# A fused convolution-attention layer on one core: how TensorE's tanh sums are ordered among its other work

## The diff under test

Four edits in the planner and its stages; the instructions, their sizes and their waits are the same, only the orders in which the engines go through them, and what follows from them (semaphore counts, bank choices), are laid out anew. The planner now counts 0.09 us on TensorE for each switch between tanh sums and anything else, and counts no gap between a stage and one behind it on the same engine (0.03 us before). In the plan, the first tanh sum of a block waits for all accumulations of the block before, not its own piece alone, and the context products have rank 3 instead of 1 (the tanh sums have 2).

```diff
-        in_bank = {}
+        in_bank, turned = {}, False
...
+            if e == "PE" and (key[0] == "TR") != turned:
+                turned = not turned
+                span += 0.09
             clock[e] = at + span
...
-                ready[y] = max(ready[y], end + (self.HOP if y[0] != e else 0.03))
+                ready[y] = max(ready[y], end + (self.HOP if y[0] != e else 0.0))
...
                 behind = [prior_t, prior_tr]
-                if g == 0 and x.before[t] is not None:
-                    behind.append(("DVE", "C", x.before[t], t))
+                if g == 0 and t == x.ts[0]:
+                    behind += [("DVE", "C", x.before[u], u) for u in x.ts if x.before[u] is not None]
                 prior_tr = put("PE", "TR", (R, t), 0.03 + 0.86 * w, behind, 2)
...
-        put("PE", "C", (n, t), 0.05 + 0.86 * w, done, 1)
+        put("PE", "C", (n, t), 0.05 + 0.86 * w, done, 3)
```

## What the kernel has to compute

```python
# layer 0, per image: x is [4, 128, 64, 64], HW = 4096
e1, e2, asm = conv1x1(gn(x), w1), conv1x1(gn(x), w2), conv1x1(gn(x), wa)   # 64, 64 and 128 channels, PReLU
score = softmax(einsum('nci,ncj->nij', e1, e2), axis=2)                     # 4096 x 4096 per image
x = x + einsum('nij,ncj->nci', score, asm)
# layer 1, tokens t [4, 4096, 128], A = 16
f, g = ln(t) @ W1[:128], ln(t) @ W1[128:]
th = tanh(f[:, :, None, :] + g[:, None, :, :] + b1)                         # every query-key pair, 16 values
e = exp(einsum('bija,a->bij', th, w2[:, 0]) + b2[0]) * strict_lower_triangle
t = t + einsum('bij,bjh->bih', e / (sum(e, -1) + 1e-10), ln(t))
# then an expert layer: gate softmax over tokens, top 8 per expert, two matmuls with gelu, scatter-add
```

## Baseline

| | before |
|---|---|
| median of three runs | 6187.79 us (6170.6 to 6203.92) |
| the profiled execution | 6179.02 us, span 6177.2 us |
| PE busy | 5525.7 us (89%) |
| ACT busy | 4999.0 us (81%) |
| DVE, POOL busy | 2151.3 us, 2015.0 us |
| PE matmuls of the tanh sums (L896) | 18432 in 2324.9 us |
| PE waiting for the tanh (L836) | 328.7 us |
| ACT waiting: QK (L924) / PV (L934) / TR before a tanh (L896) / TR before exp_scores (L896) | 344.5 / 112.9 / 229.3 / 107.9 us |
| chain of waits | PE 69%, issue 13%, ACT 10%, DVE 6% |
| granted TensorE clock, mean | 0.947 |

### Its profile

One profiled execution on the slowest core, in us unless ns is written; L12 is line 12 of the kernel. 1 busy time (PEld: TensorE's weight loads), 2 busy tenths in 40 slices (PEclk: granted clock), 3 DMA queues, 4 the chain that ended last, 5 costly groups with the idle time before them and its releaser, 6 DMA issues.

```text
span 6177.2 us, 73459 instructions
## 1 busy us (share of the span) xinstructions
PE 5525.7 (89%) x29478; PEld 1611.1 (26%) x29588; DVE 2151.3 (35%) x3588; ACT 4999.0 (81%) x4234; POOL 2015.0 (33%) x1644
## 2 busy tenths in 40 slices
PE   6999988999999978999999988999999986766756
PEld 2233222222223222222223232222223231111122
DVE  8521137641212257641212257641212161000232
ACT  0127889999888889999888879999888889999930
POOL 0265431124454511124454511125455521111100
PEclk8999999999999989999999979999999998889966
DMA  0000000000000010000000010000000010000037
GB/s 24 1 14 7 8 28 4 1 1 4 11 8 14 8 44 4 1 1 4 11 8 14 9 30 18 1 1 4 8 11 14 8 33 6 1 1 1 11 139 235
DMA packets 31282, 115.99 MB, mean 19 GB/s; under 512 B 4512, under 2 KB 5088, under 8 KB 25632
## 3 DMA queue, kind: packets, MB, share of 16 engines
q1 hardware_dynamic: 30944, 111.30, 5.4%
HBM read 81.60 MB, written 29.49 MB: 18 GB/s over the span
## 4 chain that ended last, share of the span: by engine, by line
PE 69%; issue 13%; ACT 10%; DVE 6%; POOL 2%; DMA 1%; SPq 0%; POOLq 0%; ACTq 0%; DVEq 0%
PE ps L896 24%; PE ps L934 15%; PE ps L920 8%; ACT tanh_slots L836 8%; PE ps L907 6%; PE ps L1012 6%; DVE row_max_parts L1293 3%; PE ps L924 3%; POOL context_and_exp_sums L789 2%; PE ps L974 1%; PE ps L1108 1%; ACT exp_scores L848 1%; PE ps L1053 1%; PE ps L951 1%; DMA eo_scratch<-asm_tokens 1%
## 5 line engine op out<-in xcount | busy, mean ns | idle before, releaser
L836 ACT ACTIVATE tanh_slots<-query_part,key_part 128x2048 f32<-128x2048 f32 (+41 forms) x3072 | 4180.5, 1431 | 233.8 <-PE ps L896 229.3
L896 PE MATMUL ps<-tanh_slots,packed 128*32 128x512 f32 (+2 forms) x18432 | 2324.9, 593 | 356.1 <-ACT tanh_slots L836 328.7
L789 POOL TENSOR_TENSOR context_and_exp_sums<-context_and_exp_sums,exp_scores 128x512 f32<-128x512 f32 (+3 forms) x544 | 648.3, 1196 | 2072.8 <-ACT exp_scores L848 1573.0
L934 PE MATMUL ps<-_tokens_second_and_probs,asm_tokens 128*128 128x512 f32 x2048 | 1015.1, 619 | 1.8 <-DVE tmp_low L1149 1.8
L802 POOL TENSOR_TENSOR conv_prob_sums<-conv_prob_sums,_tokens_second_and_probs 128x512 f32<-128x512 f32 x480 | 612.7, 1276 | 1155.3 <-ACT _tokens_second_and_probs L857 1154.1
L857 ACT ACTIVATE _tokens_second_and_probs<-ps 128x1024 f32<-128x1024 f32 x512 | 519.5, 1015 | 518.5 <-PE ps L924 344.5
L896 PEld LDWEIGHTS ps<-tanh_slots,packed 128*32 128x32 f32 x18432 | 419.3, 112 | 1660.3 <-ACT tanh_slots L836 921.9
L1143 DVE TENSOR_TENSOR context_and_exp_sums<-context_and_exp_sums,ps 128x512 f32<-128x512 f32 (+3 forms) x544 | 345.2, 637 | 1241.1 <-PE ps L907 1239.9
L1293 DVE TENSOR_REDUCE row_max_parts<-ps 128x1 f32<-128x512 f32 x1024 | 653.2, 684 | 300.8 <-PE ps L1012 300.8
L804 POOL TENSOR_TENSOR conv_prob_sums<-conv_prob_sums,_tokens_second_and_probs 128x512 f32<-128x512 f32 x480 | 616.9, 1285 | 37.6
L920 PE MATMUL ps<-e_twice,e_and_minus_max 64*128 64x512 f32 x2048 | 580.4, 644 | 13.7 <-DMA e_and_minus_max<-minus_max_pieces 13.7
(11 more groups left out here) (146 smaller groups left out, 2573.3 us busy)
## 6 DMA issues: line engine op xcount, KB each, us to landing
tanh_slots<-in_wg SPq DMA_DIRECT2D x12, 2048.0 KB, 10.6
y_scratch<-residual_chunks SPq DMA_DIRECT2D x64, 256.0 KB, 2.0
residual_chunks<-y_scratch SPq DMA_DIRECT2D x64, 256.0 KB, 2.8
residual_chunks<-in_x SPq DMA_DIRECT2D x32, 256.0 KB, 2.7
query_part<-in_x SPq DMA_DIRECT2D x4, 1024.0 KB, 5.1
normed_tokens_first<-in_x SPq DMA_DIRECT2D x4, 1024.0 KB, 7.1
p_scratch<-e_twice SPq DMA_DIRECT2D x4, 1024.0 KB, 6.7
query_part<-in_wg SPq DMA_DIRECT2D x2, 2048.0 KB, 13.5
```

Of the source, the lines that this page charges most:

```text
L789: pool.tensor_tensor(dst, dst, src, ALU.add).then_inc(s_ds, 1)
L836: nc.scalar.activation(S[:, 4 * (R % 2) + k, q:SUP], F[:, SUP * blk.s + q:SUP * blk.s + SUP], ACT.Tanh, bias=keypart(blk.b, kg, kg + 1)).t ...
L896: last = mm(PS[32 * k:32 * k + 32, t, off:CHUNK], w2k[:, g, :], S[:, 4 * (R % 2) + k, CHUNK * t + off:CHUNK * t + CHUNK], start=(g == 0), ...
L934: last = mm(PVB, VT[:, 2 * p + u, :], PROB[:, P % 2, u, :], start=(p == 0 and u == 0), stop=(p == PPC - 1 and u == 1))
```

## Measured

Run time went down by 1.3%.

The changed kernel takes 6107.41 us (median of four, 6104.15 to 6109.12) against 6195.85 us for the kernel before beside it. The ratio is 0.9869, 95% interval 0.9844 to 0.9894. The forecast was 6015 us.

A forecast was written before the change was run, and what follows sets the result against it. TensorE was taken to bound the kernel where tanh sums and convolution run together; 300 us of switches saved there, capped by ScalarE to about 170 us, gave 6015 us, with 5890 to 6140 us holding it 8 times in 10.

The forecast's parts named there:

- TensorE bounds most of the kernel, and joining the tanh sums frees it: Where tanh sums and convolution attention run together, TensorE is the limit: busy 628 of 630 us from 1370 to 2000 us.
- What one separated sum costs, forecast 0.14 + 0.18, some 0.3 us: TensorE time lost per tanh sum set apart, 0.14 on the sum and 0.18 on the wide product beside it.
- about 1000 pairs of switches: 300 us: On TensorE, of 2304 sums an estimated 1500 stand alone; whole rounds remove about 1000 switch pairs, 300 us.
- Only TensorE's busy time would change, its idle time would not: On TensorE, the forecast's sum counted 300 us of busy time saved, cut to about 170, with no term for idle time.
- ScalarE would cap the gain at 93 to 94% busy: In TensorE-bound stretches, ScalarE, busy some 90% between 500 and 5000 us, limits the shrinking to about 170 us.
- The other side, ScalarE standing before the convolution's exponentials and late keys, 6250 us: Longer sum runs delay QK and PV; ScalarE's 344.5 us QK wait grows by half, about 6250 us; slower had chance 0.11.
- The first sum's longer wait: In the last tanh part, bound by ScalarE, a block's first sum waits for all four accumulations, perhaps losing a few us.

## Afterwards

### Why the prediction was half right

**TensorE bounds most of the kernel, and joining the tanh sums frees it: right.** The prediction had TensorE as the limit where tanh sums and convolution run together. A planner in the program lays out every engine's order; its 0.03 us gap after each stage let another stage step in after nearly every sum. With that gap set to zero and nothing else changed the kernel took 6008.6 us, 2.8% less than before; with it put back into the changed kernel it took 6196.2 us, the time before. In the changed kernel the sums stand in 613 unbroken runs on TensorE instead of 1784.

**What one separated sum costs, forecast 0.14 + 0.18, some 0.3 us: twice too much.** The prediction took 0.14 us on the side of the sum and 0.18 us on that of the wide product, and about 1000 pairs of switches: 300 us. TensorE's busy time fell by 171 us (some 190 with the records that the trace before lacks) for 1171 runs fewer, 0.15 to 0.16 us each. That is no fixed price: with the 0.09 us that the plan counts per switch taken out, the runs are as many and TensorE is busy another 32 us less. The 0.14 us on the side of the sum was right: counted from start to next start the sums take 160 us less, 0.136 us for each run. The 0.18 us on the wide side was read from context products with another context product beside them, and counted for every neighbour. The context products did gain 55 us. But most neighbours are the convolution's score products (QK) and value products (PV), and these gained nothing and 8 us. A value product between two sums, in the timeline of TensorE before:
```profile
1613.63 1.98 PE L934 MATMUL ps<-_tokens_second_and_probs,asm_tokens 128*128 128x512 f32 x4
1615.55 1.06 PE L896 MATMUL ps<-tanh_slots,packed 128*32 128x512 f32 x8
```
and after, two together between sums, one between other products over the full array, and one between score products:
```profile
2981.40 3.70 PE L937 MATMUL ps<-_tokens_second_and_probs,asm_tokens 128*128 128x512 f32 x8
2985.03 2.35 PE L899 MATMUL ps<-tanh_slots,packed 128*32 128x256 f32 x24
...
3141.04 1.12 PE L971 MATMUL ps<-normed_channels,packed 128*128 128x512 f32 x2
3142.01 1.88 PE L937 MATMUL ps<-_tokens_second_and_probs,asm_tokens 128*128 128x512 f32 x4
3143.72 2.06 PE L977 MATMUL ps<-normed_channels,packed 128*128 128x64 f32 x16
...
3149.01 1.13 PE L923 MATMUL ps<-e_twice,e_and_minus_max 64*128 64x512 f32 x4
3150.07 0.39 PE L927 MATMUL ps<-e_and_minus_max,ones_short 3*128 3x512 bf16 x2
3150.39 1.98 PE L937 MATMUL ps<-_tokens_second_and_probs,asm_tokens 128*128 128x512 f32 x4
3152.30 1.13 PE L923 MATMUL ps<-e_twice,e_and_minus_max 64*128 64x512 f32 x4
```
From start to next start a value product takes 1.92 us between sums and 1.91 us between score products: taking a sum out from between a value and a score product saves nothing on the wide side. Only beside another product over the full array is it cheaper (1.71 us; the second of two adds 3.63 - 1.91 = 1.72). The Trainium skill, page "TensorEngine Tiling (Array Packing)", section "Key Properties", says that changing the tiling mode, not just the tile, drains TensorE. By that rule the score products, which take in 64 rows (their two short matmuls 3), are a mode of their own just as the sums with their 32 columns are, and these numbers agree.

**Only TensorE's busy time would change, its idle time would not: this step failed.** A rise of idle time is in no term of the forecast's sum, and it is where half of the gain went. TensorE was idle 752 us instead of 652 (some 630 with the missing records). The main cause is one number in the planner, the 0.09 us that it now counts for each switch. With that number alone taken out of the changed kernel it took 5989.4 us instead of 6107.4, with the same 613 runs, 673 us of idle time, and 199 us less than before.

How it does so, the plan and the trace together suggest. Each image's tanh runs in a short and a long part, and in the changed kernel stretches without tanh, pauses, lie between the parts. For the sums and the value products the plan's own spans already held the switches: a round of four full sums is 4 x 0.89 = 3.56 us in it, and 1.00 + 3 x 0.86 = 3.58 us on the chip; a value product is 1.90 in it and 1.91 on the chip. With 0.09 us more at each end, the plan takes TensorE for fuller beside the tanh and lays fewer other stages there: 171 of the 512 convolution steps outside the tanh parts instead of 140. The chip then goes through that order as it stands. In the third image's long part ScalarE sets the length either way (892.1 and 892.8 us). The plan with the 0.09 us leaves TensorE 58 us idle there, and the chip 81; without it they agree, 60 and 64 us. What was not done there follows in a pause (89.3 us instead of 64.7) in which ScalarE has little to do. When about the same amount was counted on the sums, and not at the switches, the kernel took 6069.6 us: 80 of the 118 us came back.

The plan is not too long everywhere. It counts 1.25 us for a score product with its two short matmuls, which take 1.38 us in the rows above (3149.01 to 3150.39), and 1.81 us for a full tanh, which takes 1.89 us on ScalarE from its start to the next. So what the runs show is that adding to TensorE alone tipped the balance between the two engines; a plan with the measured spans of both was not run.

**ScalarE would cap the gain at 93 to 94% busy: wrong.** The prediction cut its 300 us to 170 by this cap. Over the third image ScalarE is busy 1235.5 of 1385.7 us, 89% as before, and 91% without the switch cost. Within the tanh parts it is at its limit (97%), but in the pauses between them it is not; the mean hid two stages with different limits. That the 170 us came out at TensorE's saving in busy time (171 us), and near what the gap edit alone brings (about 176 us), is luck: a saving put twice too high, cut by a cap that was not reached.

**The other side, ScalarE standing before the convolution's exponentials and late keys, 6250 us: the waits came in part, the time did not.** Its wait for score products grew from 344.5 to 416.7 us and that for keys from 3.9 to 111.8 us. But these waits show where the loss appears, not what causes it. With the gap edit alone ScalarE waits for the keys as long (105.3 us), and the kernel is about 100 us faster. Laying the convolution's products ahead of the sums removed every pause and all but 1.3 us of the wait for keys, and the kernel took 6242.8 us, with TensorE idle 855 us.

**The first sum's longer wait and the rank of the context products: no loss, as far as the runs tell.** The prediction had the last tanh part lose a few us to the first sum's wait. With both edits put back the changed kernel took 6099.5 us, 8 us less. Without the switch cost, the kernel that has these two edits took 5989.4 us and the one without 6008.6. The last part did lose, 36 us (818.2 to 854.1), but it takes 852.8 us with the gap edit alone too, without that wait. ScalarE waits 35.5 us for tanh sums in it, 8.1 before, and TensorE has more of the other work to do there (585.7 us busy against 564.9).

### What to carry to other kernels

When orders are laid out by a planner, a span in it is a claim about the chip: count a cost only if the stage spans, measured among their neighbours, don't hold it already, measure those of every engine that can be the limit, and test each number by itself, since one of 0.09 us moved this kernel by 2%. Write a forecast as the busy time and the idle time of the limiting engine, both; a change of order that saves the first can raise the second. And price a switch from the neighbours that will really be next to each other afterwards, not from the pair that happens to stand in the timeline.

### What the runs showed of the hardware beyond that

A product over the full array costs the same beside narrow sums and beside score products, which take in 64 rows and 3 (1.92 and 1.91 us for four matmul records), and 0.2 us less beside its own kind (1.71 to 1.72), at full clock (granted clock 1.00 in these rows). TensorE's weight loads read busier after the change (PEld 1758.1 us against 1611.1 for the same work) while its matmul side read 171 us less, so weight load time is no measure of the cost of switches.
